# Gated cross-attention with a routed expert layer: quiet batches gather the pool rows into idle row buffers, and VectorE adds them

### What does this kernel compute?

```python
# x: 64 x 512 x 512, ctx: 64 x 77 x 1024, all float32
def xattn(embeds, patch_embeds, patch_lens):
    h = rmsnorm(embeds, g_res) @ W_in + b_in             # 512 tokens of a batch
    h_patch = rmsnorm(patch_embeds, g_init)[..., :512]   # 77 patches of a batch
    depool = scan(h_patch)                               # a decaying running sum over the 77 patches
    plug = clip(cumsum(boundary_mask) - 1, 0, 76)        # which patch each token takes
    return depool[batch, plug] + h

x = x + tanh(g_xattn) * xattn(layernorm(x), ctx, lens)
x = x + tanh(g_ffn) * ffn(layernorm(x))   # 2 of 8 experts per token, at most 1024 tokens each
```

### Which lines change?

The pool rows of a quiet batch no longer go into `x1` by an accumulating DMA. GpSimd issues plain indirect gathers into `rows[k]`, which no longer wait for `x1`, and stand ahead of `root` in GpSimd's order. VectorE adds `rows` to `x1` tile by tile, one batch later, behind its own `x1` operation of that tile (for the last batch, at once). SyncE stores batch b-1 while batch b runs, ahead of the load of batch b+4, when VectorE has summed it.

```diff
 # SyncE
+                def store_summed(b, k):
+                    row_tiles = x1_dram[b].rearrange("(t p) d -> p t d", p=P)
+                    if b == BATCH - 1:
+                        eng.wait_ge(summed, TPB * (b - FIRST_GATHERED + 1) - 1)
+                        eng.dma_start(row_tiles[:, 0:TPB - 1], x1[k][:, 0:TPB - 1]).then_inc(x1_stored[k], DMA)
+                        eng.wait_ge(summed, TPB * (b - FIRST_GATHERED + 1))
+                        eng.dma_start(row_tiles[:, TPB - 1:], x1[k][:, TPB - 1:]).then_inc(x1_stored[k], DMA)
+                    else:
+                        if b >= FIRST_GATHERED:
+                            eng.wait_ge(summed, TPB * (b - FIRST_GATHERED + 1))
+                        eng.dma_start(row_tiles, x1[k][:]).then_inc(x1_stored[k], DMA)
                 def gathered_batch(b, k):
                     if b + 1 < BATCH:
                         store_gated(b + 1)
+                    if b >= FIRST_GATHERED:
+                        store_summed(b - 1, (k - 1) % GROUP)
                     eng.wait_ge(x1_ready, TPB * (b + 1))
                     if b + GROUP < BATCH:
                         load(b + GROUP, k)
-                    if b >= FIRST_GATHERED:
-                        eng.wait_ge(added[k], added_of(b))
-                    ... (stores batch b)
+                    if b == BATCH - 1:
+                        store_summed(b, k)
 # GpSimd
-                def add_gathered(b, k):
+                def gather_pool(b, k):
                     hold(eng, gated_stored[b % 2], stored_of(b), passed)
+                    if b >= FIRST_GATHERED + GROUP:
+                        hold(eng, summed, TPB * (b - GROUP - FIRST_GATHERED + 1), passed)
                     for t in range(TPB):
-                        hold(eng, x1_ready, TPB * b + t + 1, passed)
                         column = t // 2 * BATCH + b
                         eng.indirect_dma_start(
-                            x1[k][:, t, :], None, pool_dram[k], bass.IndirectOffsetOnAxis(plug_rows[:, t % 2, column:column + 1], 0),
-                            bounds_check=PATCHES - 1, oob_is_err=True, compute_op=ALU.add).then_inc(added[k], DMA)
+                            rows[k][:, t, 0:D], None, pool_dram[k], bass.IndirectOffsetOnAxis(plug_rows[:, t % 2, column:column + 1], 0),
+                            bounds_check=PATCHES - 1, oob_is_err=False).then_inc(gathered[k], DMA)
                 def quiet_batch(b, k):
                     if b == FIRST_GATHERED:
                         hold(eng, plug_rows_ready, 1, passed)
+                        for i in range(GROUP):
+                            hold(eng, entered[i], ENTRIES * (ROUTED - (i > 0)), passed)
                     if b + 1 < BATCH:
                         lo_patch(b + 1, (k + 1) % GROUP)
+                    if b >= FIRST_GATHERED:
+                        gather_pool(b, k)
                     if b + 2 < BATCH:
                         root(b + 2, (k + 2) % GROUP)
-                    if b >= FIRST_GATHERED:
-                        add_gathered(b, k)
 # VectorE
+                def add_gathered(b, k, t):
+                    if t == 0:
+                        eng.wait_ge(gathered[k], gathered_of(b))
+                    eng.wait_ge(x1_ready, TPB * b + t + 1)
+                    eng.tensor_tensor(x1[k][:, t, :], x1[k][:, t, :], rows[k][:, t, 0:D], ALU.add).then_inc(summed, 1)
                 def quiet_batch(b, k):
                     for t in range(TPB):
                         ...
                         add_tile(n, b // GROUP, k, t)
+                        if b > FIRST_GATHERED:
+                            add_gathered(b - 1, (k - 1) % GROUP, t)
+                    if end:
+                        for t in range(TPB):
+                            add_gathered(b, k, t)
```

More of the change, by code:

```diff
@@ L267, in mix @@
         gated_stored = [sem(f"gated_stored{i}") for i in range(2)]
-        added = [sem(f"added{i}") for i in range(GROUP)]
+        gathered = [sem(f"gathered{i}") for i in range(GROUP)]
+        summed = sem("summed")
         passed = sem("passed_mix")
@@ L320, in stored_of, with gathered_of @@
             return DMA * ((b - FIRST_GATHERED) // 2 + 1)
-        def added_of(b):
+        def gathered_of(b):
             return TPB * DMA * ((b - FIRST_GATHERED) // GROUP + 1)
@@ L414, in store_gated @@
                     eng.dma_start(pool_dram[b % GROUP], gated_pool[b % 2]).then_inc(gated_stored[b % 2], DMA)
+                def store_summed(b, k):
[9 more added lines that the diff above has]
+                        eng.dma_start(row_tiles, x1[k][:]).then_inc(x1_stored[k], DMA)
                 def gathered_batch(b, k):
-                    row_tiles = x1_dram[b].rearrange("(t p) d -> p t d", p=P)
                     if b + 1 < BATCH:
                         store_gated(b + 1)
+                    if b >= FIRST_GATHERED:
+                        store_summed(b - 1, (k - 1) % GROUP)
                     eng.wait_ge(x1_ready, TPB * (b + 1))
@@ L422, in gathered_batch @@
                         load(b + GROUP, k)
-                    if b >= FIRST_GATHERED:
-                        eng.wait_ge(added[k], added_of(b))
-                    halves_of_last = (slice(0, TPB - 1), slice(TPB - 1, TPB)) if b == BATCH - 1 else (slice(0, TPB),)
-                    for own in halves_of_last:
-                        eng.dma_start(row_tiles[:, own], x1[k][:, own]).then_inc(x1_stored[k], DMA)
+                    if b == BATCH - 1:
+                        store_summed(b, k)
                 def load_first_quarter():
```

### What did one profiled run look like?

The page is one execution under the profiler, slowest core; times in us unless marked ns, Lnnn a source line. Parts: engine busy times, 40 slices in busy tenths (PEclk is TensorE's granted clock), DMA queues, the critical chain, the costliest instruction groups (busy, mean ns, idle before and its releaser), DMA issues. The chain is left out here.

```text
span 2187.9 us, 29704 instructions
## 1 busy us (share of the span) xinstructions
PE 2089.7 (96%) x10087; PEld 1720.8 (79%) x10087; DVE 1125.6 (51%) x2497; ACT 837.0 (38%) x1353; POOL 726.3 (33%) x579
## 2 busy tenths in 40 slices
PE   5999999999999999898889999999999999999998
PEld 4888888877777777777668888888888888888887
DVE  7888787666666666666443243333424334243331
ACT  3556565544444444444333131231313223132230
POOL 2155555655565556656500301102011020210202
PEclk8999999999999999999989999999999999999999
DMA  4466643899999989999851422224222232332301
GB/s 141 138 217 212 235 142 115 221 241 238 247 236 234 246 224 251 238 233 243 214 168 56 136 90 92 91 64 138 77 96 86 77 125 77 101 105 63 122 22 58
DMA packets 189228, 334.14 MB, mean 153 GB/s; under 512 B 26480, under 2 KB 61300, under 8 KB 189111
## 3 DMA queue, kind: packets, MB, share of 16 engines
q1 hardware_dynamic: 140428, 231.03, 33.6%
q0 software_dynamic: 45632, 99.92, 19.7%
q10 hardware_dynamic: 3051, 1.73, 0.3%
HBM read 224.20 MB, written 119.05 MB: 157 GB/s over the span
## 5 line engine op out<-in xcount | busy, mean ns | idle before, releaser
L579 PE MATMUL ps_o<-w_hi,xt_hi 128*128 128x512 f32 x1024 | 430.4, 420 | 0.0
L581 PE MATMUL ps_o<-w_hi,xt_lo 128*128 128x512 f32 x1024 | 409.3, 400 | 0.0
L580 PE MATMUL ps_o<-w_lo,xt_hi 128*128 128x512 f32 x1024 | 407.4, 398 | 0.0
L1240 POOL DMA_INDIRECT out_x<-new,this_ids x64 | 68.4, 1069 | 873.1 <-DVE new L1443 873.1
L513 POOL DMA_INDIRECT x<-pool_dram,plug_rows x188 | 304.3, 1619 | 58.2 <-issue 50.1
L717 ACT ACTIVATE xt_hi<-ps_t 128x512 fp32r<-128x512 f32 x256 | 151.9, 593 | 353.2 <-PE ps_t L553 353.2
L880 DVE SCALAR_TENSOR_TENSOR x<-ps_o,gate,x_in 128x512 f32<-128x512 f32 x256 | 191.1, 747 | 145.0 <-PE ps_o L581 116.5
L1432 DVE TENSOR_TENSOR prod<-ps_a,silu 128x512 f32<-128x512 f32 x128 | 88.5, 692 | 301.8 <-PE ps_a L1283 280.0
L581 PEld LDWEIGHTS ps_o<-w_hi,xt_lo 128*128 128x128 f32 x1024 | 196.6, 192 | 45.0
L579 PEld LDWEIGHTS ps_o<-w_hi,xt_hi 128*128 128x128 f32 x1024 | 197.4, 193 | 36.5
L580 PEld LDWEIGHTS ps_o<-w_lo,xt_hi 128*128 128x128 f32 x1024 | 198.0, 193 | 35.2
(11 more groups left out here) (136 smaller groups left out, 3667.4 us busy)
## 6 DMA issues: line engine op xcount, KB each, us to landing
x_in<-in_x SPq DMA_DIRECT2D x64, 1024.0 KB
out_x<-x SPq DMA_DIRECT2D x63, 1024.0 KB, 6.6
c_in<-in_ctx SPq DMA_DIRECT2D x64, 308.0 KB
tok<-tokens_dram SPq DMA_DIRECT2D x64, 256.0 KB, 2.8
o_raw<-in_W_out SPq DMA_DIRECT2D x64, 256.0 KB, 4.4
weights<-in_W SPq DMA_DIRECT2D x16, 512.0 KB, 3.8
weights<-in_V SPq DMA_DIRECT2D x16, 512.0 KB, 5.5
wv_raw<-in_W SPq DMA_DIRECT2D x16, 512.0 KB, 4.0
```

Source lines behind the costliest of these rows:

```text
L579: eng.matmul(ps_o[j][:], xt_hi[j][:, own], w_hi[:, c, :], start=c == 0, stop=False)
L580: eng.matmul(ps_o[j][:], xt_hi[j][:, own], w_lo[:, c, :], start=False, stop=False)
L581: mm = eng.matmul(ps_o[j][:], xt_lo[j][:, own], w_hi[:, c, :], start=False, stop=last and c == KC - 1)
```

### What were the times without the change?

| what | value |
|---|---|
| median of 3 runs | 2189.18 us |
| the profiled execution, its own time | 2189.74 us |
| its span in the trace | 2187.9 us |
| TensorE matmul busy (PE) | 2089.7 us, 96% |
| VectorE busy (DVE) | 1125.6 us, 51% |
| ScalarE busy (ACT) | 837.0 us, 38% |
| GpSimd busy (POOL) | 726.3 us, 33% |
| bytes moved by DMA | 334.14 MB, mean 153 GB/s |
| first and last accumulating gather (L513) start at | 393.4 and 1085.2 us |
| those gathers, from issue to landing, min/median/max | 4.5/9.2/13.5 us |

### What happened to the run time?

The kernel now needs 3.3% less time.

The changed kernel takes 2114.98 us (median of 5 runs, 2113.14 to 2116.30) against 2190.29 us of the kernel before (median of 5 runs): a ratio of 0.9665, 95% interval 0.9645 to 0.9686, so 75 us or 3.4% faster. The profiled execution took 2114.98 us, with a span of 2113.2 us.

The account below looks back on a forecast made before the run. The prediction took full DMA engines to bound the quiet stretch, with TensorE the bound after the change. Idle time 47, plus 5 for the clock, plus 6 at the end, less about 8 for late loads: 50 us, so 2139 us (2115 to 2178).

Parts of the forecast that it names:

- So loads come late because the engines are full.: Quiet stretch: DMA engines, busy 0.94 of it, set the pace; VectorE's statistics waited 82.4 us for loads, TensorE idled 47.4.
- The price of an accumulating gather: Quiet stretch: plain gathers cost per byte what hardware-queue transfers cost; DMA demand falls from 93% to about 75%, below TensorE's 93%.
- The clock: Quiet stretch: the granted clock, 0.97, rises when TensorE no longer pauses, winning 5 us.
- The size of the idle time: Quiet stretch: TensorE's idle time, nearly all ahead of the transposes, is mostly won, counted as 47 us.
- The 8 us set aside for loads that stay late: Quiet stretch: about 8 us taken off the gain because some loads would still come late.
- The end: Step into the expert part: last gathers no longer start after x1, so it shortens by 5 to 8 us, counted as 6.
- VectorE's adds: Quiet stretch: four adds per batch at 0.75 us, about 141 us in all, fit VectorE's room; nothing counted beyond some jitter.
- The feared way to a slower kernel: Gathers behind lo_patch land late, VectorE holds up TensorE about 2 us in each of 47 batches: about 2230 us; slower, 0.10.

### Why the direction was right and the reason was not

The prediction gave 2139 us (2115 to 2178) and a faster kernel. The kernel became faster, by 75 us instead of 50: 2114.98 us, at the very low end of the range (0.02 us below it). The mechanism that it gave, DMA engines that are full and become free when the gathers no longer accumulate, is not the one that the runs showed. That the direction came out owes something to luck: the change makes the gathers cheaper and also issues them earlier, and either alone shortens the wait that really held up the loads. Plain gathers at the old place took 2120.2 us, accumulating ones at the new place, with the adds on VectorE, 2125.6.

**The main cause of the gain: the input loads come in time again, because SyncE no longer issues them behind a store that waits for late gathers.** Before, the accumulating gathers of a batch started after its `x1` and had landed 16.5 us after it in the mean, while TensorE needs 13.46 us a batch. SyncE, which issues in order, stood at that batch's store, fell behind, and issued the load of a later batch 2.9 us late and behind the store's 1 MB. ScalarE and VectorE waited 83 us for such loads, and TensorE stood idle for 48 us of the 704 that these batches took. With the load moved ahead of that store and nothing else changed, the gathers still accumulating, the kernel took 2120.9 us: the 47 gathered batches took 632.6 us, as with the whole change. The change gets there by another way: the gathers start 8.4 us ahead of the end of their batch's `x1` and the store of the batch before, still ahead of the load, is free 14.1 us after its own `x1`, so the load goes out 1.05 us after `x1`.

**The step that failed: "So loads come late because the engines are full."** The prediction read it from a DMA busy share of 0.94, beside VectorE's waits for loads. With the load moved ahead of the waiting store and the gathers still accumulating, the share was 1.02 at 268 GB/s and TensorE was busy 600.00 us of 600. With the changed kernel and a further 1 MB store in each batch the engines moved 343 GB/s at a share of 0.97, against 237 GB/s at 0.94 before, and the time rose by 8 us only. So a share of 0.94 was no bound; that it can pass 1 shows that packets are counted while they overlap. The Trainium skill says the like, in "Perfetto Trace Analysis", section "Identifying the Most-Contended Engine": for DMA, occupancy misleads with 16 engines, and the use of the memory's bandwidth is to be looked at instead. These runs agree: nearly the same share stood beside 237 and 343 GB/s.

**The price of an accumulating gather was right, but it acted by another path.** The prediction had plain gathers cost per byte what SyncE's transfers cost, so that the demand on the engines falls below TensorE's. They do cost that: 3.1 us of all engines for a MB against 5.8. With the old order kept and only the accumulation taken out, the kernel took 2120.2 us, the time that a capacity limit also forecasts. But the gathers are issued faster there (1.0 us each against 1.6) and land a little sooner (8.4 us in the median against 9.2), so the store went out 12.9 us after `x1`, inside a batch's 13.46, and the loads 0.9 us late. One run that meets a forecast did not prove its reason; the run with accumulating gathers and the load first told the two apart.

**Late issue alone was not enough either.** With the load issued nearly as late as before (2.3 us in the mean instead of 2.9) but ahead of the store, the kernel took 2122.4 us, and loads were waited for by 13 us instead of 82. In these runs the long waits came only with both, lateness and the store's bytes ahead. The Trainium skill, "DMA: Bandwidth & Descriptors", section "Queues, rings and completion order", says that each DMA engine takes the descriptors of SyncE's queue in ring order. The traces fit that: where they were waited for, loads took 15.2 us from issue to landing behind the store and 12.7 us ahead of it. It is not the whole: behind a store, but issued only 1.05 us late, they were there within 13.5 us, with accumulating gathers too. Why the late ones took longer stays open.

**The clock was the term most mis-sized: 5 us forecast, 24.2 measured** (busy time 656.05 us before, 631.81 after, for the same instructions). The row of the kernel before showed most of the price: a granted clock of 0.97 over 656 us of busy time is about 20 us by itself (0.03 x 656), as far as two digits go; what makes up the other 4 was not taken apart. Slower stretches lie behind pauses. Two windows of the kernel before:

```profile
680.00:685.00 5.00, 2.04 (x9) 1.38 (x9) 3.10 (x6) 2.96 (x5) 4.43 (x3) 0.97 1.06 281
685.00:690.00 5.00, 5.00 (x21) 4.17 (x21) 2.50 (x5) 1.30 (x2) 0.00 (x0) 0.69 1.07 279
```

TensorE worked 2.04 us of the first 5; in the next 5 the granted clock was 0.69, a mixture of its two levels, 1.2 and 2.4 GHz. So, over the whole stretch, the pauses cost their own length and about half as much again (24.2 beside 47.4).

**The size of the idle time was right, though not what caused it:** 47 us forecast, 47.4 won. The 8 us set aside for loads that stay late were not needed: none was waited for.

**The end was right:** 6 us forecast, 5.6 measured (21.5 to 15.9 us from the last `x1` to the first expert matmul). This is what the change has over moving the load alone (21.8 us there): the last batch's gathers are issued ahead of the end of its `x1`, not behind it.

**VectorE's adds were rightly counted as nothing.** An add took 0.68 us (0.75 forecast), VectorE was busy 512 us of 600, and TensorE did not pause. **The feared way to a slower kernel**, gathers landing after VectorE's first add, did not show in the changed kernel: a gather instruction took 1.09 us, not 1.6, and landing 4.9 us. It showed, small, with accumulating gathers in the changed order: VectorE waited 45 us for them, and the kernel took 2125.6 us, about 11 more, not the 2230 us feared. (That figure does not follow closely from its terms either: 2 us in each of 47 batches is 94 us, and half of that on top of 2189 us gives 2236.)

### What carries over to other kernels?

Before a high DMA share is called a bound, look at the issuing engine's own rows: a gap ahead of a store, with a prefetch load behind it, can be an order problem, and putting the load first tests it. Compare the time by which the slowest transfer that an in-order engine waits for has landed (16.5 us after `x1` here) with the length of one turn of the loop (13.46 us): where it is longer, everything behind that wait slips. A share can be tested by adding plain bytes, as the further 1 MB a batch here (8 us more in 2115); if the time hardly moves, it was no limit.

### What did the runs show of the hardware beyond that?

An accumulating indirect gather of 128 rows of 2 KB took GpSimd 1.62 us to issue, a plain one 1.09. Their landing depended as much on when they were issued and what else was under way: in the median 9.2 us for accumulating ones and 8.4 for plain ones behind `x1`, 6.8 and 4.9 when issued ahead of it, and 7.8 for plain ones issued ahead of it beside a further 1 MB store a batch. The software queue counted 45632 packets over the whole span with accumulation and 33600 without, for the same 99.92 MB. The DMA share can stand at 1.02, and at nearly the same share the engines moved anything from 237 to 343 GB/s.
